# Attention outputs rounded to fp8 inside the attention's steps, with the projection running on behind them

## The diff under test

The outputs of a pair of steps now go through scaling (ScalarE, in the odd step) and rounding (VectorE, in the even step after it) before one round of stores. The projection has no stage of its own: its buffers lie over those of the context's keys, its groups 0 and 1 are loaded in step N-3 and multiplied between the products of steps N-2 and N-1, into the banks of the keys and scores; groups 2 to 5 follow, then 6 and 7 tile by tile. Each tile is then added to the input and normed twice by itself (`TileNorm`). The inputs of the sparse attention are loaded at the end of the attention, and the first barrier is gone; the stage's semaphores are cleared by GpSimd behind the norms instead of during the projection. In the first stage, ScalarE's three weight splits of a block are issued together. The buffers that live on are placed ahead of the attention (`Tail`).

```diff
 def tensor():                                   # in attend
+                if n >= N - 2:
+                    PE.wait_ge(kx_split, 4 * N)
+                    proj.products(n - N + 2, 0, acc[0])
                 if v:
                     output(n)
...
+                if n >= N - 2:
+                    proj.products(n - N + 2, 1, acc[1])
                 if k:
                     keys(n + 3, 2)
+                if n >= N - 2:
+                    PE.wait_ge(scaled, 4 * N)
+                    proj.products(n - N + 2, 2, acc[2])
...
                 if k:
                     keys(n + 3, 3)
+                if n >= N - 2:
+                    proj.products(n - N + 2, 3, acc[3])
+            for k in range(2, 6):
+                for t in range(4):
+                    proj.products(k, t, acc[t])
+            PE.wait_ge(proj.cat_in[1], 16 * 4)
+            PE.wait_ge(proj.low_done, 8)
+            for t in range(4):
+                proj.products(6, t, acc[t])
+                proj.products(7, t, acc[t])
...
 def vector():
+            def round_outputs(u):
+                V.wait_ge(o_sized, u + 1)
+                V.tensor_scalar(o_y[:], o_y[:], 448.0, -448.0, ALU.min, ALU.max).then_inc(o_clipped, 1)
+                V.tensor_scalar(o_grid[:], o_grid[:], 1.5 * 2.0 ** 14, 448.0 * 2.0 ** 20, ALU.max, ALU.min).then_inc(o_stepped, 1)
...
+                V.tensor_tensor(o_res[:], o_y[:], o_grid[:], ALU.add).then_inc(o_lifted, 1)
+                V.wait_ge(o_lifted, u + 1)
+                after(V, o_stored, 48 * u)
+                V.tensor_tensor(o_cat[:], o_res[:], o_grid[:], ALU.subtract).then_inc(o_rounded, 1)
...
-                    for c in ((0,), (1,), (2, 3), ())[t]:
+                    for c in ((0,), (1, 2, 3), (), ())[t]:
                         weights_low(n + 1, c)
...
                     softmax_bias(n + 1)
                 if n in joins:
                     ternary_make(n - MAKES - 1)
+                if v and not odd and u > 0:
+                    round_outputs(u - 1)
                 refill(3)
...
+            round_outputs(N // 2 - 1)
...
+            residual(0)
+            for t in range(4):
+                middle(t)
+                if t < 3:
+                    residual(t + 1)
+                tail.norm2.vector_apply(t, tail.xln, tail.y)
...
 def scalar():
+            def scale_outputs(u):
...
+                for h in range(4):
+                    part = slice(64 * (h % 2), 64 * (h % 2) + 64)
+                    A.activation(o_y[:, h // 2, part], o_res[:, h // 2, part], ACTF.Copy,
+                                 scale=recip_o[:, head + h:head + h + 1])
+                for h in range(2):
+                    part = slice(64 * h, 64 * h + 64)
+                    ins = A.activation(o_y[:, 2:4, part], o_res[:, 2:4, part], ACTF.Copy,
+                                       scale=recip_o[:, 2 * g + h:2 * g + h + 1])
+                ins.then_inc(o_scaled, 1)
...
+                A.activation(o_grid[:], o_y[:], ACTF.Abs, scale=2.0 ** 20).then_inc(o_sized, 1)
...
-                if n + 1 < NB and t < 3:
-                    weights_high(n + 1, t)
+                if n + 1 < NB and t == 0:
+                    for c in range(3):
+                        weights_high(n + 1, c)
...
                     prob_high(n + 1, 1)
+                if v and odd:
+                    scale_outputs(u)
                 refill(6)
...
+                if N - 3 <= n < N - 1:
+                    proj.high(n - N + 3)
...
+            for k in range(2, 8):
+                proj.high(k)
...
 def gpsimd():
+                if N - 3 <= n < N - 1:
+                    proj.low(n - N + 3)
+            for k in range(2, 8):
+                proj.low(k)
+            tail.norm1.gpsimd(0)
+            for t in range(4):
+                tail.norm2.gpsimd(t)
+                if t < 3:
+                    tail.norm1.gpsimd(t + 1)
+            G.wait_ge(proj.acc_done, 4)
+            G.wait_ge(tail.d_in, 16 * 11)
+            G.wait_ge(proj.high_done, 8)
+            core.clear_stage()
...
 def sync():
+                if n == N - 3:
+                    SP.wait_ge(kx_done, 4 * N)
...
+                    for k in range(2):
+                        proj.load_weights(k)
+                        proj.load_heads(k)
+                if n == N - 1:
+                    proj.load_weights(2)
...
-                if n >= 0:
-                    S = P // 2
-                    SP.wait_ge(o_moved, n + 1)
...
-                    if odd:
-                        store_own(u)
+                if n > 0 and not odd:
+                    store_outputs(u - 1)
...
+            proj.load_weights(3)
+            store_outputs(N // 2 - 1)
+            proj.load_heads(2)
+            proj.load_heads(3)
+            SP.wait_ge(o_moved, N)
+            tail.load()
+            for k in range(4, 8):
+                proj.load_weights(k)
+                proj.load_heads(k)
...
+class Projection:
+    ORDER = (0, 1, 4, 5, 2, 6, 3, 7)
...
+    def load_weights(self, k):
+        SP, b = self.c.SP, self.ORDER[k]
+        after(SP, self.low_done, k - 1)
...
+    def load_heads(self, k):
+        SP, b = self.c.SP, self.ORDER[k]
+        SP.wait_ge(self.o_stored, 48 * (26 + 2 * b if b < 4 else 25 + b))
+        after(SP, self.part_done, k - 1)
...
+    def high(self, k):
+        A = self.c.ACT
+        A.wait_ge(self.w_in[k % 2], 16 * (k // 2 + 1))
+        after(A, self.part_done, k - 1)
+        A.activation(self.w_hi[:, k % 2, :, :], self.w_raw[:, k % 2, :, :], ACTF.Copy).then_inc(self.high_done, 1)
...
+    def low(self, k):
+        G = self.c.POOL
+        G.wait_ge(self.high_done, k + 1)
+        G.tensor_tensor(self.w_lo[:, k % 2, :, :], self.w_raw[:, k % 2, :, :], self.w_hi[:, k % 2, :, :].bitcast(F32),
+                        ALU.subtract).then_inc(self.low_done, 1)
...
 def build(nc, dram):
-        attend(core)
-        nc.all_engine_barrier()
...
-        project_out(core, x2)
+        tail = Tail(core)
+        with ExitStack() as early:
+            tail.place(early)
+        attend(core, tail)
         nc.all_engine_barrier()
         core.release_stage()
```

More of the change, by code:

```diff
@@ L331, in keep_wk, with attend @@
                      ).then_inc(kept, 16)
-def attend(core):
+def attend(core, tail):
     x = Context(core)
@@ L392, in attend @@
         wv_raw, wv_hi, wv_lo = sb("wv_raw", [P, C, P]), sb("wv_hi", [P, C, P], F32R), sb("wv_lo", [P, C, P], F32R)
-        o_sb = sb("o_sb", [P, 2, P])
+        o_res, o_cat = sb("o_res", [P, 4, P]), sb("o_cat", [P, 4, P])
+        o_y, o_grid = sb("o_y", [P, 4, P], BF16), sb("o_grid", [P, 4, P], BF16)
+        recip_o = core.cols[:, COLS["smooth"][0]:COLS["smooth"][1]]
         own_in_sb, own_v = sb("own_qk", [P, 2, 3 * P]), sb("own_v", [P, 2, P])
         own_qT, own_kT = sb("own_qT", [P, 2, 2, 64]), sb("own_kT", [P, P])
-        own_p, own_pT, own_o = sb("own_p", [P, P]), sb("own_pT", [P, 2, P]), sb("own_o", [P, 2, P])
-        t_raw, t_below = [x.wk_raw, wv_raw], sb("t_below", [P, 2, 512], mybir.dt.uint8)
-        t_raw = [buf[:].rearrange("p c d -> p (c d)") for buf in t_raw]
+        own_p, own_pT = sb("own_p", [P, P]), sb("own_pT", [P, 2, P])
+        t_below = sb("t_below", [P, 2, 512], mybir.dt.uint8)
         t_sums, t_total, t_thr = sb("t_sums", [P, 2, 16]), sb("t_total", [P, 2]), sb("t_thr", [P, 2, 2])
@@ L402, in attend @@
         own_mx, own_sm, own_inv = sb("own_mx", [P, 2]), sb("own_sm", [P, 2]), sb("own_inv", [P, 2])
+        with ExitStack() as last:
+            proj = Projection(core, sem("o_stored"))
+            proj.place(last)
+        x.place_keys(stack)
+        ctxT_hi, ctxT_lo, wk_hi, wk_lo = x.ctxT_hi, x.ctxT_lo, x.wk_hi, x.wk_lo
+        t_raw = [buf[:].rearrange("p c d -> p (c d)") for buf in (x.wk_raw, wv_raw)]
         kx_ps = core.ps(stack, "kx_ps", [P, 2, 512])
@@ L787, in softmax_bias @@
                 V.wait_ge(scaled, 4 * (n + 1))
[L788 to L791, removed]
+                V.tensor_reduce(row_max[:], chunk_max[:], AX.X, ALU.max).then_inc(bias_step, 1)
+                V.wait_ge(bias_step, 2 * n + 1)
+                V.tensor_scalar(neg_bias[:], row_max[:], row_term, -SCALE, ALU.add, ALU.mult).then_inc(bias_step, 1)
+                V.wait_ge(bias_step, 2 * n + 2)
                 after(V, exp_done, n)
@@ L830, in own_out, with residual, middle @@
                 V.wait_ge(own_mixed, u + 1)
-                after(V, own_stored, 32 * u)
-                V.tensor_copy(own_o[:], ssq_ps[:, P:3 * P].rearrange("p (b r) -> p b r", b=2)).then_inc(own_moved, 1)
+                after(V, o_rounded, u)
+                V.tensor_copy(o_res[:, 2:4, :], ssq_ps[:, P:3 * P].rearrange("p (b r) -> p b r", b=2)).then_inc(own_moved, 1)
+            def round_outputs(u):
+                V.wait_ge(o_sized, u + 1)
+                V.tensor_scalar(o_y[:], o_y[:], 448.0, -448.0, ALU.min, ALU.max).then_inc(o_clipped, 1)
```

(192 more changed lines are left out.)

74 lines of the change are left out of this document (27 added, 47 removed).

## What the kernel has to compute

```python
        core = _gqa(q, k, v).reshape(b, s, nh * d)          # self attention, b*s = 512 tokens, nh*d = 2048
        ...
        xout = _gqa(qx, kx, vx).reshape(b, s, nh * d)       # cross attention over 1601 keys
        cat = jnp.concatenate([core, xout], axis=-1)
        catq = _div_clamp_fp8(cat, proj_smooth)             # divide, clip to 448, to bf16, to fp8 and back
        return jnp.einsum('bsi,oi->bso', catq, wproj) * (proj_in_scale * proj_w_scale)
...
    x = x + _L0_xattn_ref(_layernorm(x, axis=-1), ctx_2048, ...)
    x = x + _L0_attn_ref(_layernorm(x, axis=-1), ...)       # norms its input once more inside
    x = x + _L0_ffn_ref(_layernorm(x, axis=-1), ...)
```

## Baseline

| | before |
|---|---|
| median of 3 runs | 2126.93 us (2124.67 to 2127.19) |
| profiled execution, its time | 2127.17 us |
| profiled execution, its span | 2125.8 us |
| mean granted TensorE clock | 0.961 |
| TensorE busy | 1947.5 us (92%) |
| VectorE busy | 1159.1 us (55%) |
| ScalarE busy | 939.0 us (44%) |
| GpSimd busy | 686.4 us (32%) |

### One profiled run, no edit

The page is one execution under the profiler, slowest core; times in us unless marked ns, Lnnn a source line. Parts: engine busy times, 40 slices in busy tenths (PEclk is TensorE's granted clock), DMA queues, the critical chain, the costliest instruction groups (busy, mean ns, idle before and its releaser), DMA issues. The chain is left out here.

```text
span 2125.8 us, 30938 instructions
## 1 busy us (share of the span) xinstructions
PE 1947.5 (92%) x10316; PEld 1641.5 (77%) x10316; DVE 1159.1 (55%) x2883; ACT 939.0 (44%) x1771; POOL 686.4 (32%) x734
## 2 busy tenths in 40 slices
PE   3899999999999999999999999999999994858769
PEld 3678888788888888888888888888888883642457
DVE  6565455445554554455446545554555443968743
ACT  4554344445544553354435534444544334518221
POOL 3224543322233332333333333343333322411310
PEclk9999999999999999999999999999999996989869
DMA  5775343435453543354445444443444225530020
GB/s 188 201 235 175 110 155 119 147 104 153 143 180 114 165 141 120 105 164 141 137 127 177 153 128 135 143 158 111 149 146 149 84 62 186 176 101 2 2 79 20
DMA packets 228588, 280.91 MB, mean 132 GB/s; under 512 B 63752, under 2 KB 134024, under 8 KB 228432
## 3 DMA queue, kind: packets, MB, share of 16 engines
q1 hardware_dynamic: 217936, 278.09, 41.6%
q10 hardware_dynamic: 8448, 0.43, 0.2%
q0 software_dynamic: 2048, 0.43, 0.1%
HBM read 239.10 MB, written 39.22 MB: 131 GB/s over the span
## 5 line engine op out<-in xcount | busy, mean ns | idle before, releaser
L496 PE MATMUL kx_ps<-ctxT_hi,wk_hi 128*128 128x400 f32 (+1 forms) x1024 | 366.4, 358 | 16.1 <-DVE ctxT_lo L295 14.9
L498 PE MATMUL kx_ps<-ctxT_lo,wk_hi 128*128 128x400 f32 (+1 forms) x1024 | 355.9, 348 | 0.0
L579 PE MATMUL u_ps<-ctxN_hi,pt_hi 128*128 128x512 f32 (+1 forms) x832 | 342.8, 412 | 13.5 <-DVE pt_lo L799 13.5
L500 PE MATMUL kx_ps<-ctxT_hi,wk_lo 128*128 128x400 f32 (+1 forms) x1024 | 355.2, 347 | 0.0
L580 PE MATMUL u_ps<-ctxN_lo,pt_hi 128*128 128x512 f32 (+1 forms) x832 | 331.9, 399 | 0.0
L581 PE MATMUL u_ps<-ctxN_hi,pt_lo 128*128 128x512 f32 (+1 forms) x832 | 330.2, 397 | 0.0
L799 DVE TENSOR_TENSOR pt_lo<-t_ps,pt_hi 128x512 fp32r<-128x512 f32 (+1 forms) x256 | 144.5, 587 | 277.1 <-ACT pt_hi L1039 277.1
L1008 ACT ACTIVATE kx_hi<-kx_ps 128x400 fp32r<-128x400 f32 (+1 forms) x256 | 129.3, 505 | 346.2 <-PE kx_ps L500 342.8
L726 DVE TENSOR_TENSOR kx_lo<-kx_ps,kx_hi 128x400 fp32r<-128x400 f32 (+1 forms) x256 | 147.0, 574 | 219.8 <-ACT sq L1010 219.6
L1039 ACT ACTIVATE pt_hi<-t_ps 128x512 fp32r<-128x512 f32 (+1 forms) x256 | 125.3, 523 | 286.2 <-PE t_ps L564 286.2
L781 DVE CUSTOM_DVE_ANT_0 prob<-sc_ps,rstd_bc 128x400 f32<-128x400 f32 (+2 forms) x256 | 136.4, 570 | 146.3 <-PE sc_ps L552 146.3
(11 more groups left out here) (247 smaller groups left out, 3647.6 us busy)
## 6 DMA issues: line engine op xcount, KB each, us to landing
rstd_bc<-scratch_rstd SPq DMA_DIRECT2D x64, 804.0 KB, 5.9
stage<-in_ctx_t SPq DMA_DIRECT2D x96, 267.0 KB, 4.6
stage<-in_ctx_n SPq DMA_DIRECT2D x96, 256.0 KB, 6.2
wk_hi<-scratch_wk_s SPq DMA_DIRECT2D x56, 256.0 KB, 3.2
wk_lo<-scratch_wk_s SPq DMA_DIRECT2D x56, 256.0 KB, 3.7
wv_hi<-scratch_wv_s SPq DMA_DIRECT2D x56, 256.0 KB, 4.9
wv_lo<-scratch_wv_s SPq DMA_DIRECT2D x56, 256.0 KB, 5.2
scratch_own_rows<-out_sb SPq DMA_DIRECT2D x32, 256.0 KB, 3.1
```

The lines of the kernel that those rows point to most:

```text
L496: PE.matmul(kx_ps[:, j % 2, 0:w], wk_hi[:, g % 2, i, :], ctxT_hi[:, i, c0:c0 + w], start=(i == 0), stop=False)
L498: PE.matmul(kx_ps[:, j % 2, 0:w], wk_hi[:, g % 2, i, :], ctxT_lo[:, i, c0:c0 + w], start=False, stop=False)
L500: mm = PE.matmul(kx_ps[:, j % 2, 0:w], wk_lo[:, g % 2, i, :], ctxT_hi[:, i, c0:c0 + w], start=False, stop=(i == C - 1))
L579: PE.matmul(u_ps[:], pt_hi[0:w, t % 2, cols], ctxN_hi[0:w, y, :], start=(y == 0), stop=False)
```

## Measured

New time over old: 0.984, so faster.

The change made the kernel faster: 2091.27 us (median; 2090.52 to 2093.97) against 2125.8 us, a ratio of 0.984 with a 95% interval of 0.9823 to 0.9857, that is 34.5 us. The time lies 2 us above the forecast and inside its range.

| stretch | before | after | difference |
|---|---|---|---|
| start to the first product of probabilities and values | 181.8 | 173.7 | -8.1 |
| from there to the end of the last attention product | 1595.8 | 1591.8 | -4.0 |
| from there to the sparse attention's first transposes | 123.1 | 98.7 | -24.4 |
| from there to the end | 225.1 | 225.0 | -0.1 |

What follows compares the result with a forecast made beforehand. TensorE bounds the steady attention steps, VectorE's rounding the projection stage. A gain of about 42.5 us there, less 5 us in the steps, nets about 38 us: 2089 us forecast, range 2066 to 2110.

Steps and rivals of the forecast that it cites:

- VectorE's four passes set the pace of the old stage: In the projection, VectorE, busy 9.84 of 10 us, rounds each group in four passes, so groups come about 10 us apart.
- Scaling and rounding in the steps would cost 5 us: Attention steps: per pair 2.6 us of VectorE and 2.3 us of ScalarE, the latter where context is refilled; 5 us lost.
- The rival: Rounding lands on every attention step's path: 32 pairs times 4.9 us is 157 us, time 2241 us; slower given 0.03.
- The stretch from the attention's last product to the sparse attention: Between last attention product and first sparse attention transposes: some 122 us falls to 79.5 us, a gain of about 42.5.
- 4 + 11: After the last attention product: 4 us for inserted products that do not hide, 11 us until group 2 starts.
- 43.5 + 7 + 3: Projection: 43.5 us for 192 products, 7 us waiting before groups 6 and 7, 3 us at the lower clock.
- The 7 us before the last two groups: Projection: groups 6 and 7 wait 7 us for the last split (1.9 + 5.4 us).
- Norms of the last tile: End of the projection: 6 us for the last tile's two norms.
- Clearing and barrier: Before the sparse attention's transposes: 5 us for clearing semaphores and the barrier.

## Afterwards

### Why the prediction was right

The main cause of the measured 34.5 us is that VectorE's rounding left the projection's stage: with the rounding alone left out of the kernel before, the time fell by 19.9 us, and TensorE ran the groups 7.2 us apart instead of about 10. Of the rest, 5 to 9 us are the two groups hidden between the attention's last steps (with their products put behind those steps the kernel took 2100.4 us), and some 7 us have nothing to do with the projection: the new order of the weight splits in the first stage (with the old order put back, 2097.7 us). These overlap and were measured in different kernels, so they don't have to add up exactly.

- *VectorE's four passes set the pace of the old stage, about 10 us a group.* Right, but alone they were not 10 us of work. The timeline of the kernel before shows a pass seven times as long as the same pass elsewhere, and it is the one that meets GpSimd's split of the weights:

```profile
1794.03 0.69 DVE L206 TENSOR_SCALAR y_c<-y_c 128x2048 bf16<-128x2048 bf16 x1 [12.19 <-ACT grid_c L200]
...
1802.06 6.57 POOL L1536 TENSOR_TENSOR wp_lo<-wp_raw,wp_hi 128x2048 fp32r<-128x2048 f32 x1
...
1804.15 5.04 DVE L206 TENSOR_SCALAR y_c<-y_c 128x2048 bf16<-128x2048 bf16 x1
...
1809.11 0.68 DVE L207 TENSOR_SCALAR grid_c<-grid_c 128x2048 bf16<-128x2048 bf16 x1
...
1809.88 2.29 DVE L211 TENSOR_TENSOR lift_c<-y_c,grid_c 128x2048 f32<-128x2048 bf16 x1
...
1812.21 2.29 DVE L213 TENSOR_TENSOR catq<-lift_c,grid_c 128x2048 fp32r<-128x2048 f32 x1
```

  The pass on line 206 takes 0.69 us, and 5.04 us when GpSimd's split is under way; it ends 0.6 us after the split. Each of the eight groups has one such pass, either this one (5.04 to 5.08 us) or one of the last two (6.49 to 6.59 us for 2.29). At their shortest the four passes are 0.69 + 0.68 + 2.29 + 2.29 = 5.95 us, less than the 7.2 us of the products. By these durations the pace of 10 us came from rounding and split standing in each other's way; no run took the split away and left the rounding. The Trainium skill, "SBUF — State Buffer", "Who interferes with whom", says that VectorE in a mode that takes two ports contends with GpSimd for a shared pair of ports: whichever issues first has it for the whole instruction, and the other is blocked. The 5.04 us beside 0.69 agree.

  The changed kernel has a second case: a product of one element a partition took 0.10 us on VectorE before, and 4.47 us here, where it starts 0.09 us behind a split (1770.80 to 1775.34 us) and ends with it:

```profile
1770.89 4.47 DVE L1054 TENSOR_TENSOR psc<-rows 128x1 f32<-128x1 f32 x1
```

- *Scaling and rounding in the steps would cost 5 us.* They cost nothing that can be told. VectorE's passes in the steps, one line each with shortest, median and longest ns (the clip, not shown, takes 0.285 us as the first one does), were never held up:

```profile
L865 DVE TENSOR_SCALAR o_grid<-o_grid x32: 281/285/303, 239.1 to 1769.2; 128x512 bf16<-128x512 bf16 x32
L868 DVE TENSOR_TENSOR o_res<-o_y,o_grid x32: 691/692/694, 239.5 to 1769.5; 128x512 f32<-128x512 bf16 x32
L871 DVE TENSOR_TENSOR o_cat<-o_res,o_grid x32: 691/692/694, 240.2 to 1770.3; 128x512 f32<-128x512 f32 x32
```

  Together they are 0.285 + 0.285 + 0.692 + 0.692 = 1.95 us for a pair of steps, for which 2.6 was estimated; ScalarE's passes took 2.4 us at the last pair, for which 2.3 was estimated. In every step VectorE was idle for at least 6 us and ScalarE for at least 8 us. TensorE's wait ahead of the key products, where ScalarE's part was to fall, grew by 1.1 us (16.1 to 17.2). The rival, 157 us if this fell on the path of every step, is out: the stretch of the steps fell from 1595.8 to 1591.8 us, with 40 products of the projection in it.

- *The stretch from the attention's last product to the sparse attention falls from 122 to 79.5 us.* Before, it was 123.1 us (the transposes start at 1900.74 us, not at 1901.7). After, it is 98.7 us, and the step that failed is the sum of its small terms. Up to group 2: forecast 4 + 11, measured 12.5 us (1765.53 to 1778.04). Products with their stalls and the lower clock: forecast 43.5 + 7 + 3 = 53.5, measured 65.0. The 7 us before the last two groups came as forecast (7.21). A like stall of 7.49 us before group 4 had been left out: the load of its weights stood behind the sparse attention's twelve loads in one queue (two of these held it for 4.89 us beside the projection's loads, and for 0.50 us each in the kernel before, where they were issued after the projection); with those moved behind the projection's own loads the kernel took 2081.6 us, 9.7 less. Each of the three restarts ran about ten products 0.43 us apart instead of 0.23, some 6 us in all where 3 had been put for the lower clock. Norms of the last tile: forecast 6, measured 7.8. Clearing and barrier: forecast 5, measured 13.4, the largest miss.

- *Clearing and barrier.* The clears and GpSimd's drain stand behind the last norm, one after the other, in the changed kernel (engine's queue, operation, count: shortest, median, longest in ns, first and last start):

```profile
L74 POOLq EVENT_SEMAPHORE_RANGE_CLEAR  x119: 44/44/48, 1849.7 to 1858.4; - x119
...
L2165 POOLq DRAIN  x1: 5292/5292/5292, 1858.5 to 1858.5; - x1
...
L2165 DVEq DRAIN  x1: 586/586/586, 1850.3 to 1850.3; - x1
```

  In the kernel before, both ran while others worked, the clears during the first loads and the drain before the last products were done (1883.5 us). In the last line the transposes wait 17.21 us behind those products:

```profile
L74 POOLq EVENT_SEMAPHORE_RANGE_CLEAR  x117: 44/44/48, 1781.4 to 1789.9; - x117
...
L2028 POOLq DRAIN  x1: 4952/4952/4952, 1865.2 to 1865.2; - x1
...
1900.74 3.96 PE L160 MATMUL b_ps_d<-ident,y_d 128*128 128x128 f32 x16 [17.21 <-DVE y_d L137]
```

  With the clears moved to an idle time of GpSimd the kernel took 2086.2 us, and 5.2 us of the drain still stood between the last norm and the transposes. So the gain of norming tile by tile was paid out again: from the last product to the first transposes it was 17.2 us before and is 21.2 us after.

- *Nothing changes ahead of the steps* (the forecast had no term for it). Wrong by 8.1 us, and in favour. The reordered weight splits were in the diff and not in the sum. In the kernel before TensorE waits 10.3 us for low parts of the weights in the first stage; in the changed kernel 4.6 us are left, ended by no engine, and with the old order they are back at 10.8 us, with the time at 2097.7 us. The steps themselves became 4.0 us shorter instead of 5 longer; that cause stays open, and executions of the same steps differed by 2.2 us.

So the main mechanism was right, but the time came within 2 us by luck, because two terms missed in opposite directions: the stretch from the last attention product to the transposes was 19 us longer than forecast, and the stretches ahead of it 17 us shorter.

### What to carry to other kernels

When a serial stage is dissolved, price what it had been covering: setting semaphores back, draining an engine at a barrier and loads for the next stage cost nothing beside a busy engine, and their full length behind the last one. A queue served in order is part of the path; loads that are needed late belong behind those that are needed soon. And read every hunk of a diff for what it does to the waits of its own stage: the reordered splits here were worth about a fifth of the gain.

### What the runs showed of the hardware

- A barrier of all engines is not free for GpSimd: its drain took 5.29 us in the changed kernel and 5.83 us with the clears moved, with no more than 0.6 us of computing left on GpSimd when it began; VectorE's drain in the same barrier took 0.59 us. Clearing 119 semaphores took 8.7 us, 0.07 us each.
- A pass of VectorE over 128x2048 elements took 0.69 us alone and 5.04 us beside a subtraction of GpSimd, and the subtraction itself 4.5 us with VectorE idle and up to 6.57 us beside its passes.
- At the projection's three restarts in the changed kernel, behind 6.59, 7.49 and 7.21 us of waiting, TensorE ran at half of the full clock (granted 0.50 from 1778 to 1782, 1802 to 1806 and 1826 to 1830 us) and then at the full one (1.00 from 1783 to 1787, 1807 to 1811 and 1831 to 1835 us). In the kernel before, each of three gaps of 2.6 us was followed by some eight products 0.43 us apart (granted 0.57 from 1826 to 1830 us).
